# Cross-attention softmax weights cut by keys: ten transposed blocks per tile in place of sixteen, with a new order of work

## The diff under test

The softmax weights `z` of a tile are no longer laid out head by head. The first 64 keys of all 16 heads come first, 1024 columns, cut into eight blocks of 128 (64 keys x 2 heads); the last 13 keys of all heads follow, 208 columns, cut into two blocks of 104 (13 keys x 8 heads). So there are ten transposes of a tile, in three turns of the `PT` banks (4, 2 and 4 blocks), and three copies to `pT`. Each set of four heads now takes three matmuls in place of four, with 128, 128 and 104 keys-by-heads as rows. The values `v2` are laid out to match, with zeros where row and column belong to different heads; for that the context of each tile is loaded with its first 64 keys twice and its last 13 keys eight times, the projection of values is done in two passes (A and B), and the copies of the B pass multiply by a mask. VectorE's subtraction of the maximum is cut into two instructions. The lags and the order of steps are new on all four engines, and so is the order in which the shared banks are used.

```diff
+KA = 64
+KB = NK - KA
+CG = 2 * KA + 8 * KB
...
-USES = [("k2T", 3), ("kp0", 2), ("kp1", 2), ("pvT1", 5), ("pv2", 5), ("pvT2", 5), ("pv3", 5), ("v2", 4),
...
+USES = [("pvT3", 7), ("vA", 6), ("q", 4), ("aoT", 7), ("vB", 6), ("x2", 7), ("kv0", 4), ("pv0", 6), ("kv1", 4),
...
-        cg = sb("cg", [CK, 2, T * NK])
+        cg = sb("cg", [CK, 2, T * CG])
-        v2 = sb("v2", [NK, T, NH, 64])
+        v2 = sb("v2", [P, T, 3 * HG, 64])
+        maskB = sb("maskB", [8 * KB, 8])
...
+            def values2_A(g):
+
+                pe.wait_ge(ctx_in[g % 2], (g // 2 + 1) * (2 + T) * 16)
+                dst, done = begin("vA", g)
                 for b in range(T):
+                    ins = pe.matmul(dst[:, b * P:(b + 1) * P], cg[:, g % 2, b * CG:b * CG + 2 * KA],
+                                    wC_s[:, 1], start=True, stop=True)
+                ins.then_inc(done, 1)
+
+            def values2_B(g):
+
+                pe.wait_ge(ctx_in[g % 2], (g // 2 + 1) * (2 + T) * 16)
+                dst, done = begin("vB", g)
+                for b in range(T):
+                    ins = pe.matmul(dst[0:8 * KB, b * P:(b + 1) * P], cg[:, g % 2, b * CG + 2 * KA:(b + 1) * CG],
+                                    wC_s[:, 1], start=True, stop=True)
                 ins.then_inc(done, 1)
...
-                for h in range(HG):
-                    at = (c * HG + h) * NK
-                    ins = pe.transpose(PT[c % 2][0:NK, h * P:(h + 1) * P], z[:, b % 2, at:at + NK], ident[:])
+                turn = n * 3 + c
+                at_least(pe, pt_freed, turn - 1)
+                if c == 1:
+
+                    for pair in range(2):
+                        ins = pe.transpose(PT[turn % 2][0:8 * KB, pair * P:(pair + 1) * P],
+                                           z[:, b % 2, NH * KA + pair * 8 * KB:NH * KA + (pair + 1) * 8 * KB], ident[:])
+                else:
+
+                    for m in range(4):
+                        at = (2 * c + m) * P
+                        ins = pe.transpose(PT[turn % 2][:, m * P:(m + 1) * P], z[:, b % 2, at:at + P], ident[:])
                 ins.then_inc(pt_filled, 1)
...
-                for j in range(HG):
+                for piece in range(3):
                     for half in range(2):
-                        h = (2 * pair + half) * HG + j
-                        ins = pe.matmul(pv[64 * half:64 * half + 64, pair * P:(pair + 1) * P], v2[:, b, h, :],
-                                        pT[:, b % 2, h * P:(h + 1) * P], start=(j == 0), stop=(j == HG - 1))
+                        q = 2 * pair + half
+                        rows = 8 * KB if piece == 2 else P
+                        at = (4 + pair) * P if piece == 2 else (6 * pair + 2 * half + piece) * P
+                        ins = pe.matmul(pv[64 * half:64 * half + 64, pair * P:(pair + 1) * P],
+                                        v2[0:rows, b, 3 * q + piece, :], pT[0:rows, b % 2, at:at + P],
+                                        start=(piece == 0), stop=(piece == 2))
...
             def load_ctx(g):
                 c = T * NK
                 after(sp, filled, "k2T", g - 2)
-                after(sp, filled, "v2", g - 2)
-                sp.dma_start(cg[:, g % 2, :], ctxT[:, g * c:(g + 1) * c]).then_inc(ctx_in[g % 2], 16)
+                after(sp, filled, "vA", g - 2)
+                after(sp, filled, "vB", g - 2)
+                src = ctxT[:, g * c:(g + 1) * c].rearrange("c (b k) -> c b k", b=T)
+                dst = cg[:, g % 2, :].rearrange("c (b k) -> c b k", k=CG)
+                sp.dma_start(dst[:, :, KA:KA + NK], src).then_inc(ctx_in[g % 2], 16)
+                sp.dma_start(dst[:, :, 0:KA], src[:, :, 0:KA]).then_inc(ctx_in[g % 2], 16)
+                for b in range(T):
+                    sp.dma_start(dst[:, b, KA + NK:CG].rearrange("c (n k) -> c n k", k=KB),
+                                 bc(src[:, b, KA:NK], 1, 7)).then_inc(ctx_in[g % 2], 16)
...
+            def values2_A(g):
...
+                into = v2[:].rearrange("k b (q c) w -> k (b q) (c w)", c=3)[:, :, 0:2 * 80]
+                for odd in range(2):
+                    rows = slice(KA * odd, KA * odd + KA)
+                    got = bank[m][rows, :].rearrange("k (v c o d) -> k v c o d", c=2, o=2, d=HD)[:, :, :, odd, :]
+                    ins = act.copy(into[rows].rearrange("k v (c w) -> k v c w", c=2)[:, :, :, odd * HD:(odd + 1) * HD],
+                                   got)
+                ins.then_inc(freed[m], 1)
+
+            def values2_B(g):
...
+                for o in range(2):
+                    for j in range(HG):
+                        h = HG * o + j
+                        ins = act.activation(into[:, :, o, 2, j * HD:(j + 1) * HD], got[:, :, o, j, :], ACT.Copy,
+                                             scale=maskB[:, h:h + 1])
+                ins.then_inc(freed[m], 1)
...
-                act.wait_ge(pt_filled, n * 4 + c + 1)
-                act.copy(pT[:, b % 2, c * 512:(c + 1) * 512], PT[c % 2][0:NK, :]).then_inc(pt_freed, 1)
+                turn = n * 3 + c
+                act.wait_ge(pt_filled, turn + 1)
+                if c == 1:
+                    act.copy(pT[0:8 * KB, b % 2, 4 * P:6 * P], PT[turn % 2][0:8 * KB, 0:2 * P]).then_inc(pt_freed, 1)
+                else:
+                    at = 3 * c * P
+                    act.copy(pT[:, b % 2, at:at + 4 * P], PT[turn % 2][:]).then_inc(pt_freed, 1)
...
             def shifted(g, b):
...
+                for keys, at in ((slice(0, KA), 0), (slice(KA, NK), NH * KA)):
+                    n_keys = keys.stop - keys.start
+                    ins = dve.scalar_tensor_tensor(
+                        out=z[:, b % 2, at:at + NH * n_keys].rearrange("p (h k) -> p h k", k=n_keys),
+                        in0=heads[:, :, keys], scalar=-CLAMP, in1=bc(mclip[:], 2, n_keys),
+                        op0=ALU.max, op1=ALU.subtract)
+                ins.then_inc(z_ready, 1)
```

More of the change, by code:

```diff
@@ L49 @@
 FIRST = 2
+BANKS = 2
+KA = 64
+KB = NK - KA
+CG = 2 * KA + 8 * KB
 ROW = P + 3
@@ L80, in use_of @@
     at = [n for n, _ in USES].index(name)
-    bank, i = at % 2, g + USES[at][1]
-    before = sum(1 for n, lag in USES[bank::2] for j in range(i) if live(n, j - lag))
-    return bank, before + sum(1 for n, lag in USES[bank:at:2] if live(n, i - lag))
+    bank, i = at % BANKS, g + USES[at][1]
+    before = sum(1 for n, lag in USES[bank::BANKS] for j in range(i) if live(n, j - lag))
+    return bank, before + sum(1 for n, lag in USES[bank:at:BANKS] if live(n, i - lag))
 def decoder_layer(nc, x, ctxT, wA, wC, wr, w1, w2, vrow, vcol, out, expert_rows, y_rows):
@@ L236, in decoder_layer @@
         cleared, lists_ready = sem("cleared"), sem("lists_ready")
-        filled = [sem(f"filled{m}") for m in range(2)]
-        freed = [sem(f"freed{m}") for m in range(2)]
+        filled = [sem(f"filled{m}") for m in range(BANKS)]
+        freed = [sem(f"freed{m}") for m in range(BANKS)]
         stats, moments, rs_part, rs_ready = sem("stats"), sem("moments"), sem("rs_part"), sem("rs_ready")
@@ L726, in body @@
             def body(i):
+                g = i - 7
+                if 0 <= g < NG:
+                    output_T(g, 3)
+                g = i - 6
+                if 0 <= g < NG:
+                    weights_T(g, 0, 1)
+                    weights_T(g, 0, 2)
+                    values2_A(g)
+                g = i - 4
+                if 0 <= g < NG:
+                    queries(g)
+                g = i - 6
+                if 0 <= g < NG:
+                    weights_T(g, 1, 0)
+                    weights_T(g, 1, 1)
+                g = i - 7
+                if 0 <= g < NG:
+                    heads_T(g)
+                g = i - 6
+                if 0 <= g < NG:
+                    values2_B(g)
+                g = i - 7
+                if 0 <= g < NG:
+                    heads_out(g)
+                g = i - 6
+                if 0 <= g < NG:
+                    scores(g, 3)
+                    weights_T(g, 1, 2)
+                g = i - 4
+                if 0 <= g < NG:
+                    state(g, 0)
+                g = i - 6
+                if 0 <= g < NG:
+                    by_values(g, 0, 0)
+                    by_values(g, 0, 1)
+                g = i - 4
+                if 0 <= g < NG:
+                    state(g, 1)
+                    numerators(g, 0)
+                    numerators(g, 1)
+                g = i - 6
+                if 0 <= g < NG:
+                    weights_T(g, 2, 0)
                 g = i - 5
                 if 0 <= g < NG:
-                    weights_T(g, 2, 3)
-                    weights_T(g, 3, 0)
+                    x2n_T(g)
+                g = i - 4
+                if 0 <= g < NG:
+                    context_T(g)
+                g = i - 6
+                if 0 <= g < NG:
+                    weights_T(g, 2, 1)
                 g = i - 3
                 if 0 <= g < NG:
-                    keys2(g)
-                g = i - 2
```

(205 more changed lines are left out.)

213 lines of the change are left out of this document (42 added, 171 removed).

## The computation

```python
x = x + linear_attention(_layernorm(x))            # elu(q)+1, elu(k)+1, inner layernorm
# cross-attention, query = _layernorm(x), key_value = ctx_768 (64, 77, 96)
q = (query @ Wq + bq).reshape(B, Nq, H, D).transpose(0, 2, 1, 3)        # H=16, D=8, Nq=128
k = (key_value @ Wk + bk).reshape(B, Nkv, H, D).transpose(0, 2, 1, 3)   # Nkv=77
v = (key_value @ Wv + bv).reshape(B, Nkv, H, D).transpose(0, 2, 1, 3)
attn = jnp.einsum('bhqd,bhkd->bhqk', q, k) * scale
attn = jnp.clip(attn, -CLAMP, CLAMP)
attn = jax.nn.softmax(attn, axis=-1)
x = x + jnp.einsum('bhqk,bhkd->bqhd', attn, v).reshape(B, Nq, Cq) @ Wo + bo
x = x + moe_ffn(_layernorm(x))                     # router, top 2 of 8, capacity, gelu, weighted sum
```

## Where the time went without the edit

| what | value |
|---|---|
| measured time, median of 3 | 976.08 us (975.97 to 977.68) |
| the profiled execution's own time | 979.29 us |
| span of its trace | 977.5 us |
| PE (TensorE matmul) busy | 835.5 us, 85% of the span |
| PEld (weight loads) busy | 720.7 us, 74% |
| DVE (VectorE) busy | 667.5 us, 68% |
| ACT (ScalarE) busy | 622.0 us, 64% |
| POOL (GpSimd) busy | 568.1 us, 58% |
| mean granted TensorE clock | 0.934 of full speed |
| first transfer of an expert block (start of the second stage) | 660.0 us |
| ScalarE's copies `PT` to `pT` (L987) | 256, 144.0 us in all |

### Profiler output for the unedited kernel

How to read it: one execution, slowest core, us unless ns; L and a number is a source line. 1 busy time by engine, 2 the same in 40 slices (tenths; PEclk the granted TensorE clock), 3 DMA queues, 4 the chain that set the end, 5 groups by cost and what they waited for, 6 DMA issues and landing times.

```text
span 977.5 us, 25634 instructions
## 1 busy us (share of the span) xinstructions
PE 835.5 (85%) x7507; PEld 720.7 (74%) x7507; DVE 667.5 (68%) x1795; ACT 622.0 (64%) x1181; POOL 568.1 (58%) x740
## 2 busy tenths in 40 slices
PE   2679999997999998998968789518999999999960
PEld 1457878785788776876857667418999999999960
DVE  1588988989988898899858568333545555555543
ACT  2478888884888886887856466314666666666630
POOL 6464445554487777677677656763555455554540
PEclk9899999998999999999979689758999999999985
DMA  9900000000000000000001001332222223333339
GB/s 276 384 7 6 3 6 7 7 2 6 7 24 28 23 12 23 26 12 21 31 21 44 7 24 40 117 86 59 69 66 68 68 58 84 100 100 99 98 90 304
DMA packets 70847, 61.40 MB, mean 63 GB/s; under 512 B 9051, under 2 KB 64065, under 8 KB 70496
## 3 DMA queue, kind: packets, MB, share of 16 engines
q1 hardware_dynamic: 51760, 37.34, 13.1%
q0 software_dynamic: 8704, 17.00, 5.3%
q10 hardware_dynamic: 10288, 5.89, 2.1%
HBM read 29.48 MB, written 31.75 MB: 63 GB/s over the span
## 4 chain that ended last, share of the span: by engine, by line
PE 69%; DVE 13%; issue 7%; POOL 4%; ACT 4%; DMA 4%; SPq 0%; ACTq 0%; POOLq 0%; DVEq 0%
PE S L405 14%; PE PT L416 13%; PE bank L684 10%; PE PT L668 9%; PE bank L578 8%; PE bank L584 3%; PE S L655 3%; DVE S L1381 3%; POOL expert_rows L1227 2%; DVE z L1392 2%; PE bank L396 2%; PE bank L633 1%; PE bank L644 1%; PE bank L694 1%; PE bank L600 1%
## 5 line engine op out<-in xcount | busy, mean ns | idle before, releaser
L471 POOL DMA_INDIRECT y_rows<-x_hg,xt x144 | 142.7, 991 | 148.0 <-DVE x_hg L430 126.1
L987 ACT COPY w_s<-PT 77x512 f32<-77x512 f32 x256 | 144.0, 581 | 57.6 <-PE PT L668 56.0
L405 PE MATMUL S<-xtT,hs_hn 128*128 128x128 f32 x1152 | 157.9, 281 | 0.3
L668 PE MATMUL PT<-ident,z 128*77 128x128 f32 x1024 | 154.2, 285 | 3.0 <-ACT z L979 1.5
L1227 POOL DMA_INDIRECT expert_rows<-row,slot x128 | 131.8, 1030 | 40.8 <-issue 39.0
L416 PE MATMUL PT<-xb_xbeta,z 128*128 128x128 f32 x1152 | 152.6, 276 | 0.0
L405 PEld LDWEIGHTS S<-xtT,hs_hn 128*128 128x128 f32 x1152 | 141.3, 193 | 4.2 <-issue 1.2
L416 PEld LDWEIGHTS PT<-xb_xbeta,z 128*128 128x128 f32 x1152 | 140.8, 193 | 0.0
L668 PEld LDWEIGHTS PT<-ident,z 128*77 128x77 f32 x1024 | 122.1, 153 | 24.2 <-issue 19.8
L457 ACT COPY xb_xbeta<-w_s 128x512 f32 x144 | 89.2, 619 | 78.5 <-PE PT L416 63.4
L684 PE MATMUL bank<-w_s,v 77*64 77x128 f32 x2048 | 129.4, 280 | 0.0
(11 more groups left out here) (178 smaller groups left out, 1422.7 us busy)
## 6 DMA issues: line engine op xcount, KB each, us to landing
xt<-expert_rows SPq DMA_DIRECT2D x144, 65.5 KB, 1.8
y_rows<-zeros SPq DMA_DIRECT2D x16, 512.0 KB, 6.4
xs<-x SPq DMA_DIRECT2D x16, 256.0 KB, 4.0
w_s<-w SPq DMA_DIRECT2D x2, 2048.0 KB, 10.2
qT_cT<-y_rows SPq DMA_DIRECT2D x16, 256.0 KB
w_s<-y_rows SPq DMA_DIRECT2D x16, 256.0 KB, 4.6
out<-w_s ACTq DMA_DIRECT2D x16, 256.0 KB, 5.0
y_rows<-x_hg,xt POOLq DMA_INDIRECT x144
```

The source lines that it names most:

```text
L405: ins = pe.matmul(S[:, slot % 4, c * BLK:(c + 1) * BLK], w1_e[:, slot % 2, c * P:(c + 1) * P], xtT[:, slot % 2, :], start=True, stop=True)
L471: pool.indirect_dma_start(out=y_rows[kt], out_offset=bass.IndirectOffsetOnAxis(ap=xt[:, slot, P:P + 1].bitcast(U32), axis=0), in_=ys[:, sl ...
L668: ins = pe.transpose(PT[c % 2][0:NK, h * P:(h + 1) * P], z[:, b % 2, at:at + NK], ident[:])
L987: act.copy(pT[:, b % 2, c * 512:(c + 1) * 512], PT[c % 2][0:NK, :]).then_inc(pt_freed, 1)
```

## Timing with the edit

New time over old: 0.9916, so faster.

The changed kernel takes 969.16 us (median of 19 runs, 964.43 to 975.28); the kernel before, timed beside it, 977.57 us (975.42 to 981.34). The ratio is 0.9916, with a 95% interval of 0.990 to 0.9932: faster by 8.4 us, where about 30 were forecast.

The account below looks back on a forecast made before the run. TensorE was taken to bound part of the time, then VectorE: periods of 32.5 us fall to 30 to 30.5 over some 15 groups, 30 to 37 us, less 5 us for fill, drain and packets: 946 us, range 918 to 968.

Parts of the forecast that it names:

- The work removed: TensorE, per group: small matmuls 1.9 us less, transposes 2.6 us less, second pass of values 0.88 us more; 32.5 to about 28.9 us.
- The next bound: First stage: VectorE, near 29.5 us of work per group, becomes the bound; period 30 to 30.5 us where it was 32.5.
- How many groups gain: First stage: some 15 groups at the full saving per period, 30 to 37 us in all.
- Fill, drain and packets: Deeper pipeline up to the router, and small packets at the start, some 7 us per group at 32 ns each; 5 us taken off.
- The strongest rival named: 52-byte packets cost several times 32 ns, context late for every group's key projection: near 1,000 us; slower by over 0.2% had 0.12.

## Review

### Why the prediction was wrong

The direction was right, the size was not: 946 us with a range of 918 to 968 was forecast and 969.16 us measured, a gain of 8.4 us where about 30 were expected.

**Main cause: the time that TensorE lost came back as waits on hand-offs.** In an undisturbed group (one of the seven whose distance to the next stays near the shortest) TensorE's busy time fell from 32.10 to 29.34 us, but the group only from 32.5 to 31.6. TensorE, idle for 0.4 us of a group before, now idles 2.3 us in eight short waits of 0.2 to 0.4 us, for results of VectorE and ScalarE in other steps. Over the seven undisturbed distances between the ends of successive groups that saved 5.6 us in all, where 2 to 2.5 us each were forecast, 14 to 17.5.

**The work removed: right in its terms.** The forecast took the gathering matmuls to fall by 1.9 us and the transposes by 2.6 us per group and the values to grow by 0.88. By their lines they changed by -1.7, -2.8 and +1.1 us. The sum was then taken from the length of a group, 32.5 us, and gave 28.9; from TensorE's busy time of 32.1 it gives 28.5. The changed kernel shows 29.34: TensorE's busy time fell by 2.76 us and not by 3.6, as the records of its other matmuls took up some 0.6 us more.

**The next bound: this is the step that failed.** The prediction said that VectorE becomes the bound at about 29.5 us of work and gives a period of 30 to 30.5 us. VectorE is busy only 28.7 us of 31.6, and waits for TensorE for 2 us more. It does lead the chain of waits now, with 15.7 us of its own and most of 5.6 us between instructions, but 9.7 us of that chain are TensorE's; before, 28.3 of 32.5 us were. With 3.2 us of VectorE's work taken out of each group the period fell by 0.6 us, as a chain led by TensorE came up at 31.0; with 2 us of TensorE's matmuls taken out it fell by 0.8 us in most groups (two grew, so that all seven distances together gave 1.1); with both, by 1.4 us, to 30.2, while in a window of 30 us TensorE was busy 27.3 and VectorE 25.1. No single engine sets the new period. The sum of the fullest engine's work is a lower bound of a period, and here two engines at 91% and 93% that hand results to each other in a fixed order stayed 2.3 us above it.

The Trainium skill ("Perfetto Trace Analysis", "Identifying the Most-Contended Engine") advises to improve the engine with the highest occupancy first, and to judge the headroom of TensorE by weight loads or by its share of peak arithmetic, not by matmul time. By weight loads TensorE stands at 22.9 of 31.6 us here and VectorE would be the most contended; these runs agree only in part, since VectorE leads the chain but 3.2 us less of its work gave 0.6 us. The same page's "Optimization Strategy" looks for the gaps and their releasers, and that is where the lost time stood.

**How many groups gain: wrong at the end, near in the middle.** The prediction noted that in the later stretches waits and GpSimd set the pace, and yet took 15 groups at the full saving, 30 to 37 us. There are seven undisturbed distances. The five long ones won 9.6 us, about what 2 to 2.5 us each would give, but by luck and not by the mechanism forecast, which would have shortened all five: two of them won 12.3 us (42.0 to 37.3 and 48.8 to 41.2) and three lost 2.7. The last three distances, with 6 to 7.5 us forecast as gain, cost 5.8 us. In the long stretches VectorE waits on GpSimd, which works through up to 16 row scatters in a row: 9.8 us for one residual after, and 10.5 us for a bias sum before. With half of the scatters left out, the changed kernel took 946.5 us and the kernel before 956.2 us, so the scatters cost both about 22 us and the ratio stayed 0.992. They limit where the change can gain, but do not hide a gain that it would have made.

**Fill, drain and packets.** For these the forecast took off 5 us. The fill cost nothing: the first group ended 1.6 us earlier. The drain is the 5.8 us lost at the end: the last distance grew from 15.6 to 21.5 us, and with the new layout in the old order of work it was 15.6 again. The packets were no cost: with the context stored in the repeated layout, loaded in long rows, the kernel took 968.3 us. The strongest rival named, that late context makes the kernel slower, did not come to pass. Of the two halves of the change, the layout alone gave 972.5 us (0.9941), and the new order some 2.4 us more, within the uncertainty.

What stays open is which hand-offs close the loop of 31.6 us: cuts of single engines shorten it by a fifth to two fifths of what they remove, and no run removed a hand-off by itself or took work from ScalarE or GpSimd within it. What sets the 4th and the 8th distance is open too: in the kernel before they took 42.3 and 42.5 us even with half of the scatters left out.

### What to carry to other kernels

In this case one engine was 99% busy and the next were at 86 to 89%, and of the work taken from the first only a third was paid out before the waits between them began: 0.9 of 2.8 us. Before costing such a change, look not only at the next engine's total, but at how many times in a period the full engine takes a result that another has just made; each cost 0.2 to 0.4 us here. And count the periods in which the engine really is full: others can have an owner of their own, as GpSimd's scatters were for the two longest here, and the last one paid for the new order of work with 5.9 us.

### What the runs showed of the hardware

**Small packets were cheap.** The context queue carries 55,040 packets more (51,760 to 106,800), most of 52 bytes, and its share of 16 engines' span rose from 13.1% to 17.4%: 0.174 x 16 x 967.1 less 0.131 x 16 x 977.5 is about 644 us. With all of it put down to the added packets that is an estimate of 12 ns a packet, where 32 ns were forecast from longer ones.

**A long wait costs TensorE more than the wait.** After a wait of 9.69 us 24 records of gathering matmuls took 2.83 us; 24 such records take 1.54 us in an undisturbed period. From the timeline of the changed kernel (start, us, engine, line, with the idle time before in brackets):

```profile
491.83 2.83 PE L712 MATMUL bank<-w_s,v 128*64 128x128 f32 x24 [9.69 <-DVE xs L1482]
...
495.61 2.06 PE L584 MATMUL bank<-kvm,qT_cT 128*128 128x144 f32 x8
```

The window over these records (from:to, length, busy us of PE, PEld, DVE, ACT and POOL, clock, DMA share, GB/s) shows a granted clock of 0.50, the lower level of 1.2 GHz, right after the engine had stood idle; in the clean periods it is 1.00, or 2.4 GHz:

```profile
491.50:496.50 5.00, 4.67 (x32) 4.30 (x32) 2.80 (x14) 1.75 (x5) 4.53 (x8) 0.50 0.01 3
```

The Trainium skill ("TensorE: Matmul & The Clock Gate", Part 1) describes two levels, 1.2 and 2.4 GHz, with the lower one after idleness; these rows agree.

**The same VectorE instruction took 0.80 or 1.60 us.** The bounding of 1232 columns, twice from the timeline of the changed kernel, and what GpSimd ran beside the second:

```profile
330.85 0.80 DVE L1462 TENSOR_SCALAR z<-z 128x1232 f32<-128x1232 f32 x1
...
336.63 1.60 DVE L1462 TENSOR_SCALAR z<-z 128x1232 f32<-128x1232 f32 x1
```

```profile
336.30 1.27 POOL L1249 TENSOR_TENSOR x_hg<-x_hg,xb_xbeta 128x512 f32<-128x512 f32 x1
```

Its mean rose from 896 ns before to 1011 ns after, with the same median (802 and 803 ns). Of the 64 in the changed kernel, the 14 with nothing of GpSimd beside them took 0.80 us each and the 22 beside row scatters alone 0.80 to 0.86 us; the 28 beside an elementwise instruction of GpSimd took 0.77 to 2.43 us, 1.28 in the mean (1.03 for the 25 such before). The Trainium skill ("Advanced Engine Details and Errata", "VectorE Performance Modes") says that GpSimd shares VectorE's second SBUF port and that the two block each other in its two-port modes. These rows agree with it; no run here takes GpSimd's work away to test it.
